# New step orders for the five engine queues of a four-layer tower kernel

**Profiler page.** One profiled execution on the slowest core, in us unless ns is written; L12 is line 12 of the kernel. 1 busy time (PEld: TensorE's weight loads), 2 busy tenths in 40 slices (PEclk: granted clock), 3 DMA queues, 4 the chain that ended last, 5 costly groups with the idle time before them and its releaser, 6 DMA issues.

```text
span 1872.9 us, 40589 instructions
## 1 busy us (share of the span) xinstructions
PE 1745.8 (93%) x13216; PEld 868.9 (46%) x13216; DVE 1206.1 (64%) x3079; ACT 1006.5 (54%) x1956; POOL 728.6 (39%) x687
## 2 busy tenths in 40 slices
PE   4778999999999999999999999999999999999885
PEld 2234454444455444445544444455444445544431
DVE  3336677766676776666667666676676666666640
ACT  2234555556655555565555556655555565555542
POOL 1011343434444343444443434444343444433443
PEclk8679999999999999999999999999999999999997
DMA  2000222222122222212222221122222212222222
GB/s 94 6 17 17 60 60 62 61 48 49 29 60 61 61 61 52 54 31 46 61 61 61 59 46 49 28 60 61 61 61 51 54 30 47 56 57 57 57 46 50
DMA packets 82252, 95.52 MB, mean 51 GB/s; under 512 B 23952, under 2 KB 81680, under 8 KB 82064
## 3 DMA queue, kind: packets, MB, share of 16 engines
q1 hardware_dynamic: 82192, 94.76, 21.6%
HBM read 89.70 MB, written 5.03 MB: 51 GB/s over the span
## 4 chain that ended last, share of the span: by engine, by line
PE 74%; DVE 10%; issue 9%; ACT 4%; POOL 1%; DMA 1%; DVEq 1%; POOLq 0%; SPq 0%; ACTq 0%
PE p_in L709 10%; PE p_out L724 8%; PE p_conv L485 6%; PE p_win L662 5%; PE p_bc L546 5%; PE p_bc L553 5%; PE p_win L680 3%; PE p_bc L635 3%; PE p_win L670 3%; PE p_bc L561 3%; PE p_bc L595 3%; PE p_bc L618 3%; DVE omega L1060 2%; DVE equalE L1101 2%; ACT queries L829 2%
## 5 line engine op out<-in xcount | busy, mean ns | idle before, releaser
L1224 POOL TENSOR_TENSOR scaled<-featsE,w_allE 128x468 f32<-128x468 f32 x256 | 320.5, 1273 | 56.6 <-issue 38.7
L938 ACT ACTIVATE hid_e<-p_in 128x936 f32<-128x936 f32 x256 | 242.6, 948 | 131.1 <-PE p_in L709 116.1
L709 PE MATMUL p_in<-scaled,plain 64*128 64x468 f32 x1024 | 265.7, 595 | 17.2 <-ACT hid_e L938 10.6
L724 PE MATMUL p_out<-hid_e,plain 128*64 128x468 f32 x1024 | 252.5, 572 | 2.1 <-ACT hid_e L938 2.1
L1207 POOL TENSOR_TENSOR rstdB<-varB,minus_half 117x4 f32<-117x4 f32 x32 | 32.2, 1008 | 534.4 <-DVE varB L1043 534.4
L1060 DVE TENSOR_TENSOR omega<-p_bc,plain 117x936 f32<-117x936 f32 x128 | 144.6, 1130 | 125.1 <-PE p_bc L546 125.1
L1213 POOL TENSOR_TENSOR k_head<-k_win,plain 128x512 f32<-128x512 f32 x128 | 129.8, 1048 | 149.4 <-ACT k_win L901 149.4
L553 PE MATMUL p_bc<-omega,normedB 117*64 117x468 f32 x512 | 132.7, 598 | 38.0 <-DVE omega L1060 37.9
L546 PE MATMUL p_bc<-queries,featsB 64*117 64x468 f32 x512 | 141.6, 606 | 13.2 <-ACT queries L829 7.8
L837 ACT ACTIVATE zed<-p_bc 128x468 f32<-128x468 f32 x128 | 72.1, 563 | 124.9 <-PE p_bc L553 123.5
L709 PEld LDWEIGHTS p_in<-scaled,plain 64*128 64x128 f32 x1024 | 82.9, 186 | 118.1 <-issue 66.1
(11 more groups left out here) (207 smaller groups left out, 3482.2 us busy)
## 6 DMA issues: line engine op xcount, KB each, us to landing
w_allE<-w_dramE SPq DMA_DIRECT2D x128, 468.0 KB, 6.9
w_allC<-w_dramC SPq DMA_DIRECT2D x128, 117.0 KB
x_in<-x_dram SPq DMA_DIRECT2D x32, 250.0 KB
out_dram<-y_out SPq DMA_DIRECT2D x32, 117.0 KB
plain<-plain_dram SPq DMA_DIRECT2D x1, 2175.0 KB, 10.6
w_dramE<-w_rowsE SPq DMA_DIRECT2D x32, 29.2 KB, 1.8
w_biasE<-w_dramE SPq DMA_DIRECT2D x32, 29.2 KB, 8.0
h_all<-last_dram SPq DMA_DIRECT2D x1, 520.0 KB, 11.4
```

The costliest lines, as they stand in the source:

```text
L709: last = mm(e_in[i][:, 0:N], pl("w1e", j * 128, 128, rows), scaled[j % 4][rows, :], start=True, stop=True)
L724: last = mm(p_out[rows, 0:N], pl("w2e", e * F, F), hid_e[j % 2][:, i * N:(i + 1) * N], start=(j == 0), stop=(j == NPAIR - 1))
L938: fn(hid_e[j % 2][:, :].rearrange("p (i n) -> p i n", i=2), p_in[:, :].rearrange("p (i c) -> p i c", i=2)[:, :, 0:N], ACT.Relu).then_inc(e ...
L1224: g.tensor_tensor(scaled[j % 4][:, :], feats["E"][:, :], w_all["E"][:, j * N:(j + 1) * N], ALU.mult)\
```

**Old kernel.**

| | before |
|---|---|
| median of 3 runs | 1881.69 us |
| profiled execution, its span | 1874.98 us, 1872.9 us |
| PE busy, over the span | 1745.8 us (93%) |
| PE busy in 400 to 600 us / 1200 to 1400 us | 197.00 us / 196.01 us |
| PE busy in 0 to 95 us / 95 to 200 us / 1800 to 1873 us | 56.69 us / 85.90 us / 45.76 us |
| DVE, ACT, POOL busy over the span | 64%, 54%, 39% |
| chain that ended last | PE 74%, DVE 10%, issue 9%, ACT 4% |

**Task.**

```python
h = tok(x)                         # conv of 9 taps / patch norm * sigmoid gate -> 117 tokens x 64
h = h + attn0(layernorm(h))        # B: linear attention, 8 heads: (s Q_h s^T * causal) (s E_h^T), no softmax
h = h + ffn0(layernorm(h))         # C: shared MLP + 4 experts, softmax gate, top 2
h = h + attn1(layernorm(h))        # D: window attention, 8 heads, windows of 64, relative bias, softmax
y = h + moe(h_norm), h_norm = layernorm(h)   # E: 16 experts, top 2: sum_k w_k * (relu(x w1 + b1) w2 + b2)
h = h + layernorm(y, gamma, beta)  # F, with y = h_norm + moe
```

**Patch.** Only the lists in `ORDER` change; the steps, their tiles, shapes and waits are as before, and the loop is still nine passes deep. The first pass of the loop now begins later in the cycle, so some lags differ by one with no other meaning. The main moves:

- VectorE: `E.top` (the top-2 choice) stood between `B.omega.0` and `B.omega.1`, and now stands after `B.omega.1`; `E.weights` moves behind `D.score.0`; the centring of B moves behind F's variance, and C's ahead of `E.sum`.
- GpSimd: `F.finish` moves from behind `E.mul.4` to behind `D.k`; `B.rstd` and `C.rstd` now follow `E.mul.4`, and `D.rstd` and `E.rstd` follow `E.mul.6`.
- TensorE: the eight `E.in` and `E.out` are spread anew between the steps of B, C and D; `B.query.1` moves ahead of `A.out`.
- SP: the store of F goes ahead of the first spread of E's weights.

```diff
     "sp": (
-        "A.load.0+1 E.keep.0+6 E.spread.0+6 F.store.0+8 E.spread.1+6 C.spread.0+4"),
+        "E.spread.0+6 E.spread.1+6 C.spread.0+4 A.load.0+0 E.keep.0+5 F.store.0+8"),
     "pe": (
-        "D.score.3+5 C.hs.0+4 D.mix.2+5 C.h2.0+4 E.out.0+6 C.h2.1+4 A.power.0+1 D.flip.3+5 C.h2s.0+4 E.in.1+6 "
-        "D.mix.3+5 C.mlp.0+4 D.project.0+5 E.out.1+6 C.out.0+4 D.out.0+5 E.in.2+6 B.feat.0+2 A.conv.0+1 "
-        "E.in.3+6 B.query.0+2 A.out.0+1 E.out.2+6 E.in.4+6 B.query.1+2 D.feat.0+4 E.feat.0+5 B.omega.0+2 "
-        "E.in.5+6 E.gate.0+5 D.qk.0+4 B.zed.0+2 E.out.3+6 D.v.0+4 B.omega.1+2 E.in.6+6 E.out.4+6 B.zed.1+2 "
-        "E.out.5+6 E.in.7+6 B.omega.2+2 E.rows.0+5 D.score.0+4 C.feat.0+3 B.zed.2+2 E.out.6+6 C.gate.0+3 "
-        "B.omega.3+2 E.out.7+6 B.zed.3+2 D.flip.0+4 E.fold.0+6 D.score.1+4 B.r.0+2 D.mix.0+4 B.out.0+2 "
-        "D.score.2+4 D.flip.1+4 C.h1.0+3 D.mix.1+4 C.rows.0+3 E.in.0+5 C.h1.1+3 A.load.0+0 D.flip.2+4"),
+        "D.flip.3+5 C.h2s.0+4 E.in.0+6 D.mix.3+5 C.mlp.0+4 D.project.0+5 E.in.1+6 C.out.0+4 A.conv.0+1 "
+        "B.feat.0+2 D.out.0+5 E.in.2+6 B.query.0+2 E.out.0+6 E.out.1+6 B.query.1+2 D.feat.0+4 A.out.0+1 "
+        "E.in.3+6 B.omega.0+2 D.qk.0+4 E.feat.0+5 E.out.2+6 B.zed.0+2 E.in.4+6 D.v.0+4 B.omega.1+2 E.gate.0+5 "
+        "E.in.5+6 D.score.0+4 E.out.3+6 B.zed.1+2 E.out.4+6 E.out.5+6 E.in.6+6 B.omega.2+2 E.rows.0+5 "
+        "D.score.1+4 B.zed.2+2 C.feat.0+3 D.flip.0+4 B.omega.3+2 E.in.7+6 C.gate.0+3 D.mix.0+4 B.zed.3+2 "
+        "D.score.2+4 B.r.0+2 E.out.6+6 B.out.0+2 D.flip.1+4 E.out.7+6 C.h1.0+3 C.rows.0+3 D.mix.1+4 "
+        "D.score.3+4 C.h1.1+3 D.flip.2+4 A.load.0+0 E.fold.0+6 C.hs.0+3 D.mix.2+4 C.h2.0+3 C.h2.1+3 "
+        "A.power.0+0"),
...
     "dve": (
-        "A.low.0+1 F.scale.0+7 D.score.3+5 D.mix.2+5 B.scale.0+2 A.power.0+1 C.h2.0+4 C.h2.1+4 D.mix.3+5 "
-        "C.center.0+3 A.gate.0+1 C.out.0+4 D.out.0+5 D.center.0+4 E.center.0+5 D.var.0+4 C.var.0+3 E.var.0+5 "
-        "A.fold.0+1 D.scale.0+4 E.scale.0+5 A.out.0+1 C.scale.0+3 B.omega.0+2 E.top.0+5 B.omega.1+2 "
-        "E.weights.0+5 B.center.0+1 B.omega.2+2 D.score.0+4 C.gate.0+3 B.omega.3+2 C.soft.0+3 E.sum.0+6 "
-        "C.top.0+3 D.score.1+4 B.var.0+1 D.mix.0+4 B.out.0+2 C.weights.0+3 D.score.2+4 D.mix.1+4 A.load.0+0 "
-        "F.var.0+6"),
+        "F.var.0+7 B.center.0+2 D.mix.3+5 F.scale.0+7 B.var.0+2 A.gate.0+1 B.scale.0+2 C.out.0+4 D.center.0+4 "
+        "D.var.0+4 D.out.0+5 E.center.0+5 D.scale.0+4 E.var.0+5 A.fold.0+1 E.scale.0+5 C.scale.0+3 A.out.0+1 "
+        "B.omega.0+2 B.omega.1+2 E.top.0+5 D.score.0+4 E.weights.0+5 B.omega.2+2 A.load.0+0 D.score.1+4 "
+        "B.omega.3+2 C.gate.0+3 D.mix.0+4 C.soft.0+3 C.top.0+3 B.out.0+2 C.weights.0+3 D.score.2+4 "
+        "C.center.0+2 E.sum.0+6 D.mix.1+4 D.score.3+4 D.mix.2+4 A.low.0+0 C.h2.0+3 C.h2.1+3 C.var.0+2 "
+        "A.power.0+0"),
     "pool": (
-        "E.mul.1+6 E.mul.2+6 E.mul.3+6 E.mul.4+6 A.power.0+1 F.finish.0+7 D.rstd.0+4 E.rstd.0+5 E.mul.5+6 "
-        "C.rstd.0+3 E.mul.6+6 E.mul.7+6 D.k.0+4 B.rstd.0+1 E.mul.0+5 F.rstd.0+6"),
+        "E.mul.2+6 E.mul.3+6 F.rstd.0+7 A.power.0+1 E.mul.4+6 B.rstd.0+2 C.rstd.0+3 E.mul.5+6 E.mul.6+6 "
+        "D.rstd.0+4 E.rstd.0+5 E.mul.7+6 D.k.0+4 F.finish.0+7 E.mul.0+5 E.mul.1+5"),
```

**After the run.**

| | before | after |
|---|---|---|
| median | 1881.62 us of 4 runs (1881.37 to 1885.7) | 1863.64 us of 4 runs (1860.04 to 1866.7) |
| profiled execution, its span | 1874.98 us, 1872.9 us | 1866.7 us, 1864.6 us |
| PE busy in 400 to 600 us / 1200 to 1400 us | 197.00 us / 196.01 us | 199.31 us / 199.36 us |
| DVE busy in 400 to 600 us | 138.33 us | 129.33 us |
| first sum over the experts starts at | 249.03 us | 272.90 us |

What follows compares the result with a forecast made beforehand. The prediction took TensorE to bound the kernel's middle, busy 196 to 197 of every 200 us. Removing a 0.8 us wait over 32 groups made 26 us, of which about 16 was kept: 1866 us, between 1836 and 1896.

Steps and rivals of the forecast that it cites:

- The wait that was named: TensorE's wait for VectorE's causal mask of sequence 1, behind the top-2 choice: 18.0 us between 400 and 1600 us, 0.8 us per group.
- off the path: VectorE's time lost to stretched operations, perhaps 2 us per group, claimed mostly not to delay the kernel, VectorE being 64% busy.
- The discount: Cut of the 26 us gain over 32 groups to about 16 us, for new waits expected in its place.
- new waits that the forecast named: Window scores now coming behind the top-2 choice, and rows of E's weights coming later; expected to take back some of 26 us.
- Fill and drain: The kernel's two ends, TensorE idle some 57 us in the first 200 us; claimed nearly unchanged because the depth is the same.

**Why the prediction was right, and where its reasons were not.**

The forecast was 1866 us, faster by about 16 us; measured were 1863.64 us for 1881.62, a ratio of 0.9899 (0.9872 to 0.9926).

**The cause.** In the old order VectorE's top-2 choice of the 16-expert layer ran at the same time as GpSimd's multiplication of the keys, and three of its operations with two SBUF inputs were held until one of GpSimd's ended: 1.10, 0.63 and 0.87 us where free ones of these shapes take 0.23, 0.23 and 0.16. The choice took 5.42 us, the causal mask queued behind it came late, and TensorE, busy otherwise, waited 0.8 us in every pass. With nothing changed but GpSimd's keys held until the choice was done, the choice took 3.44 us, the wait was gone, a pass took 53.03 us instead of 54.04 and the kernel 1847.47 us instead of 1882.17. In the kernel after, the choice takes 3.43 us and stands behind that mask; the wait is gone, TensorE's idle time fell from 1.00 to 0.22 us a pass, and a pass takes 53.39 us.

**The wait that was named was the right one.** The forecast put the gain on TensorE's only large wait, 18.0 us in 1200 us, for the causal mask behind the top-2 choice. It is gone after the change; one of 3.4 us for other data is left.

**What made the wait was put off the path.** The forecast said that the change takes the choice out from between the two masks, and that the time which VectorE loses to stretched operations is mostly off the path. That step failed: of the 2 us that the stretching cost the choice, 0.8 were TensorE's wait, and ending the stretching was enough to end the wait, with the choice in its old place. The move was not enough in the old lists: with the choice moved behind the mask, and ScalarE's list to match, the choice still took 4.11 us, the kernel took 1940.29 us, and TensorE waited 34.6 us in 1200, for the weights, their rows and the masks. The new lists change the place and the length together, and which of the two is needed in them was not tried apart. Elsewhere the step does hold, as the scaling of C takes 1417 ns in the run with held keys and no wait of TensorE shows for it.

**The discount was the right size by luck.** The sum was 0.8 us for 32 groups, 26 us, cut to 16 because part would turn into new waits. Measured: removing the wait alone is worth 1.00 us a pass, 25 passes go at the steady pace and not 32, and the change realises 0.64 of it, 16 us. None of the new waits that the forecast named shows: TensorE's idle time a pass is 0.22 us after the change and 0.21 with the keys held. What the change gave up was TensorE's own work, 53.17 us a pass against 52.82. The part that was looked at is the window scores, the products of keys and queries: three of four took 1.05 to 1.06 us where the old order has 0.86 to 0.91, 0.54 us more a pass; the other steps together took some 0.2 us less, which was not taken apart. With two of these scores moved to other places they took 0.86 us again, but the kernel took 1909.59 us, because TensorE then waited 1.8 us a pass for results of ScalarE.

**Fill and drain did not stay as they were.** The first sum over the experts starts at 272.90 us instead of 249.03, and the span after the 26th is 16.6 us shorter (256.9 for 273.5 us). Part is only the place of that sum in the cycle: the convolution of the seventh group starts 13.2 us later (286.71 for 273.51). TensorE's granted clock was lower in that time, 0.73 instead of 0.98 between 120 and 150 us, where 0.50 is its lower level of 1.2 GHz. Over both ends the profiled execution after lost 7.3 us (8.3 us gained in the span, 15.6 in between). By the medians, 18.0 us apart, the ends cost nothing if a pass took as long in those executions, which was not read. What sets the clock there was not tried and stays open.

**What to carry to other kernels.**

When the chain runs through a queue of small VectorE operations, look which of them are longer than their twins and what GpSimd does beside them: two-input operations that are long and end just after an operation of GpSimd were held by it here, and the cheapest cure here was one wait on the engine with slack. Moving a step in one engine's list moves its results on all others: with the top-2 choice moved behind the mask the time was 1.0305 times that before, and 1.0767 times where ScalarE's list still kept the choice's exponential ahead of a ReLU. A saving on TensorE's own work counts only if the step was not covering someone else's time.

**What the runs showed of the hardware that was not expected.**

- A wait can cost more than its length. With the choice moved and ScalarE's list left as it was, TensorE stood still for 3.2 us in a pass; the granted clock read 0.50, its level of 1.2 GHz, in the 5.7 us behind it, four expert matmuls took 1.93 us where others in that pass take about 1.05, and a pass took 59.00 us instead of 54.04, of which 2.9 us are TensorE's idle time and 2.0 us its longer work. With ScalarE's list to match, no wait of TensorE between 400 and 1600 us was longer than 0.7 us, and yet the clock read 0.50 for some 10 us once in every four or five passes.
- VectorE's operations with one SBUF input can be held too: with the keys held, a TENSOR_SCALAR of 117x4 took 0.69 us beside GpSimd's key multiplication and 0.15 us without; a reduction took 0.22 us beside it as elsewhere.
- The same pair of 128x512 matmuls (the window scores) took 0.86 to 0.91 us of the chain behind matmuls of 128 rows and 117 or 128 columns, and 1.05 us behind matmuls of 64 rows, 64 columns or 32 columns. The Trainium skill, "TensorEngine Tiling (Array Packing)", section "Key Properties", says that a change of tiling mode drains TensorE; the runs agree in these cases, with some 0.2 us each time, but not in one, behind a small matmul of 117 rows and 64 columns, where the pair took 0.87 us. That the drain is the cause is not shown.
